# All x and the shared weights loaded first, and wide tiles loaded in rows of 2 KB

### Which function is being tuned?

```python
# x: (4, 512, 256); A = -exp(A_log)
xp = einsum('bld,pd->blp', x, W_x)              # 64 for delta, 16 for B, 16 for C
delta = softplus(einsum('blr,dr->bld', xp[..., :64], W_dt) + b_dt)
A_bar = exp(einsum('bld,dn->bldn', delta, A))
Bx = einsum('bld,bln->bldn', delta, B) * x[..., None]
h = A_bar[t] * h + Bx[t];  y[t] = einsum('bdn,bn->bd', h, C[t])   # over the 512 steps
x = layernorm(x + y + x * D)
# x as 2048 tokens of 256
logits = x @ router_w;  top 2 of 8 experts, scores = softmax(top logits)
out = sum over the two of score * (silu(x @ w1_gate[e]) * (x @ w1_up[e])) @ w2[e]
shared = (silu(x @ w_gate) * (x @ w_up)) @ w_down
x = layernorm(x + out + shared)
```

### Which lines change?

Three things are changed, all in what SyncE issues. All four batches of x, the shared expert's gate and up weights (`wgu`) and its down weights (`wd`) are issued at the very beginning, each batch of x with a semaphore of its own, and the first batch in two halves; before, these loads stood among the wide loads of the first quads. The kept rows lie in DRAM as in SBUF, [128 partitions, 512 steps], stored by one transfer for both halves of the channels instead of eight of 32 rows (the first batch: by one instead of four). A wide tile still comes in four transfers of 256 KB, but each now fills one group's column of all 128 partitions with rows of 2 KB, where each before filled every fourth partition with rows of 8 KB.

```diff
-    dd_d = nc.dram_tensor("delta_rows", [NB, 2, DT, 4, GC, 4, L], F32).ap()
+    dd_d = nc.dram_tensor("delta_rows", [NB, 2, DT, P, L], F32).ap()
...
-        x_in = sem("x_in")
+        x_in = [sem(f"x_in{b}") for b in range(NB)]
+        first_x_in = sem("first_x_in")
...
         def kept_with(m):
-            return 64 * (1 + DT * m)
+            return 16 * (1 + m)
...
-                    pe.wait_ge(x_in, 16 * (m + 1))
+                    pe.wait_ge(first_x_in if m == 0 else x_in[m], 16)
                     w = shared_banks[USES[m, name][0]] if piece == "1" else fill(m, name)
                     for k in (int(piece),) if piece else range(DT):
+                        if m + k == 1:
+                            pe.wait_ge(x_in[m], 16)
...
             sp.dma_start(pk[:, :], A["pack"]).then_inc(packed, 16)
-            sp.dma_start(xT[:, :, 0:L], A["xT"][:, :, 0:L]).then_inc(x_in, 16)
+            sp.dma_start(xT[:, 0, 0:L], A["xT"][:, 0, 0:L]).then_inc(first_x_in, 16)
+            sp.dma_start(xT[:, 1, 0:L], A["xT"][:, 1, 0:L]).then_inc(x_in[0], 16)
             sp.dma_start(sel[:, :, :], A["sel"]).then_inc(sel_in, 16)
             sp.dma_start(lower_raw[:, :, :], A["lower"]).then_inc(lower_in, 16)
+            sp.dma_start(wg_raw[:, :, :, :], A["wgu"]).then_inc(shared_in, 16)
+            for b in range(1, NB):
+                sp.dma_start(xT[:, :, b * L:(b + 1) * L], A["xT"][:, :, b * L:(b + 1) * L]).then_inc(x_in[b], 16)
+            sp.dma_start(wd[:, :, :], A["wd"]).then_inc(down_in, 16)
             sp.dma_start(tok[:, :, :], A["tok"]).then_inc(tok_in, 16)

             def rows_to(m, what, dt, done):
-                for q in range(4):
-                    sp.dma_start(dd_d[m, what, dt].rearrange("k c q l -> q (k c) l")[q],
-                                 (rel_of(m), lnt)[what][32 * q:32 * q + 32, dt, :]).then_inc(done, 16)
+                sp.dma_start(dd_d[m, what, dt], (rel_of(m), lnt)[what][:, dt, :]).then_inc(done, 16)

             def keep(m, what):
                 sp.wait_ge((delta_ready, dx_ready)[what], m + 1)
-                for dt in range(DT):
-                    rows_to(m, what, dt, kept[what])
+                sp.dma_start(dd_d[m, what].rearrange("k p l -> p k l"),
+                             (rel, lnt)[what][:, :, :]).then_inc(kept[what], 16)
...
                 p = place(what, k)[1]
-                rows = dd_d[b, what, c // 4, c % 4].rearrange("c q l -> c (q l)")
-                for j in range(4):
-                    sp.dma_start(wide[what][p][j::4, :, :].rearrange("p q l -> p (q l)"),
-                                 rows[j::4, :].unsqueeze(0).to_broadcast([NS, 2, 4 * L])
+                for q in range(4):
+                    r = 32 * q + GC * (c % 4)
+                    sp.dma_start(wide[what][p][:, q, :],
+                                 dd_d[b, what, c // 4][r:r + GC, :].unsqueeze(0).to_broadcast([NS, GC, L])
                                  ).then_inc(wide_in[what][p], 16)
...
-            def load_x(b):
-                sp.wait_ge(x_in, 16 * b)
-                sp.dma_start(xT[:, :, b * L:(b + 1) * L], A["xT"][:, :, b * L:(b + 1) * L]).then_inc(x_in, 16)
-
-            load_x(1)
...
-                if k == 4:
-                    sp.dma_start(wg_raw[:, :, :, :], A["wgu"]).then_inc(shared_in, 16)
                 if k == 5:
-                    sp.dma_start(wd[:, :, :], A["wd"]).then_inc(down_in, 16)
...
                 if k == 7:
                     keep(1, 1)
-                    load_x(2)
-                    load_x(3)
```

More of the change, by code:

```diff
@@ L696, in prep @@
                     if m == 1:
-                        se.wait_ge(first_kept[1], 64)
+                        se.wait_ge(first_kept[1], 16)
                     w = filled(se, m, name)
@@ L1024, in _ @@
                in1=rw[:, :, 0, :].bitcast(F32), op=ALU.subtract).then_inc(dconst, 1)
-            ve_.wait_ge(x_in, 16)
+            ve_.wait_ge(first_x_in, 16)
+            ve_.wait_ge(x_in[0], 16)
             for dt in range(DT):
@@ L1220, in post @@
                     po.wait_ge(delta_ready, m + 1)
-                    po.wait_ge(x_in, 16 * (m + 1))
+                    po.wait_ge(x_in[m], 16)
                     alone(po)
@@ L1319, in load_wide @@
                 if b == 0 and c < 4:
-                    sp.wait_ge(first_kept[what], 64)
+                    sp.wait_ge(first_kept[what], 16)
                 else:
```

### Where does the old version spend its time?

How to read it: one execution, slowest core, us unless ns; L and a number is a source line. 1 busy time by engine, 2 the same in 40 slices (tenths; PEclk the granted TensorE clock), 3 DMA queues, 4 the chain that set the end, 5 groups by cost and what they waited for, 6 DMA issues and landing times.

```text
span 621.8 us, 8067 instructions
## 1 busy us (share of the span) xinstructions
PE 472.9 (76%) x1950; PEld 318.7 (51%) x1950; DVE 421.3 (68%) x571; ACT 236.7 (38%) x402; POOL 295.7 (48%) x258
## 2 busy tenths in 40 slices
PE   4881333666988969779597999889999999999600
PEld 1320000234535645356454778678888888888500
DVE  0698584899999999999989488644344444444235
ACT  3547422851449414445144343422223222222104
POOL 0265764983796837975368140023333333333315
PEclk9565566696998968989689999999999999999855
DMA  2599989999999997998963953577777777767393
GB/s 87 140 294 333 328 267 256 253 253 307 251 286 260 267 244 205 269 267 237 324 188 119 405 172 99 189 171 169 156 176 171 162 170 165 173 157 157 64 278 135
DMA packets 73932, 133.71 MB, mean 215 GB/s; under 512 B 14480, under 2 KB 54544, under 8 KB 64784
## 3 DMA queue, kind: packets, MB, share of 16 engines
q1 hardware_dynamic: 66736, 123.85, 69.8%
q0 software_dynamic: 7152, 9.34, 8.2%
HBM read 105.47 MB, written 31.24 MB: 220 GB/s over the span
## 4 chain that ended last, share of the span: by engine, by line
PE 34%; DMA 5%; POOL 5%; issue 3%; DVE 3%; ACT 1%; POOLq 0%; DVEq 0%; SPq 0%; ACTq 0%
PE bank L637 15%; PE bank L656 10%; PE bank L556 4%; PE bank L567 3%; POOL hc L1260 2%; DMA abp<-act_quarters 2%; DMA act_quarters<-ab 2%; PE bank L620 1%; POOL slots L1245 1%; DMA fin<-acc_rows 1%; DMA acc_rows<-ob,lst 1%; POOL fin_rs L1197 1%; DVE aT L1148 1%; PE bank L504 0%; DVE wide_dx L892 0%
## 5 line engine op out<-in xcount | busy, mean ns | idle before, releaser
L1260 POOL TENSOR_TENSOR hc<-h,cc 128x512 f32<-128x512 f32 x128 | 161.2, 1276 | 117.4 <-DVE h L909 84.6
L909 DVE TENSOR_TENSOR_SCAN h<-bank,wide_dx 128x512 f32<-128x512 f32 x128 | 151.1, 1211 | 6.4 <-ACT bank L786 2.8
L637 PE MATMUL bank<-w,xbT 128*128 x468 | 117.6, 400 | 1.6 <-DVE ab L1138 0.9
L786 ACT ACTIVATE bank<-wide_delta,aneg 128x512 f32<-128x512 f32 x120 | 80.1, 688 | 64.8 <-DVE h L909 52.6
L637 PEld LDWEIGHTS bank<-w,xbT 128*128 128x128 f32 x468 | 85.2, 188 | 18.9 <-issue 2.3
L892 DVE TENSOR_TENSOR wide_dx<-wide_dx,bank 128x2048 f32<-128x2048 f32 x31 | 70.6, 2277 | 21.9 <-DMA wide_dx<-delta_rows 21.7
L1148 DVE STREAM_TRANSPOSE aT<-abp 128x512 f32<-128x512 f32 x38 | 41.8, 1101 | 57.6 <-DMA abp<-act_quarters 54.6
L656 PE MATMUL bank<-w,aT 128*128 x312 | 75.7, 387 | 4.6 <-DVE aT L1148 4.4
L1283 POOL DMA_INDIRECT acc_rows<-ob,lst x20 | 31.2, 1560 | 94.8 <-ACT ob L854 91.0
L656 PEld LDWEIGHTS bank<-w,aT 128*128 128x128 f32 x312 | 59.9, 193 | 15.8 <-issue 6.4
L556 PE MATMUL bank<-xhi,wg_hi 128*128 128x512 f32 x128 | 49.0, 467 | 24.6 <-DVE act L991 18.0
(11 more groups left out here) (146 smaller groups left out, 526.3 us busy)
## 6 DMA issues: line engine op xcount, KB each, us to landing
wide_dx<-delta_rows SPq DMA_DIRECT2D x124, 256.0 KB, 6.2
wide_delta<-delta_rows SPq DMA_DIRECT2D x120, 256.0 KB, 5.8
act_quarters<-ab SPq DMA_DIRECT2D x38, 256.0 KB, 2.8
abp<-act_quarters SPq DMA_DIRECT2D x38, 256.0 KB, 2.9
w<-in_w SPq DMA_DIRECT2D x6, 1024.0 KB, 9.4
xb<-slots SPq DMA_DIRECT2D x39, 128.0 KB, 2.2
w_raw<-in_w SPq DMA_DIRECT2D x8, 512.0 KB, 6.2
odd_rows<-in_empty SPq DMA_DIRECT2D x1, 2176.0 KB, 19.3
```

Of the source, the lines that this page charges most:

```text
L637: mm = nc.tensor.matmul(dst[i % 2][:, :], xbT[:, i % 2, x, k, :], w1_flat[:, ds(base + ((w * DT + k) * 2 + half) * INTER, INTER)], start=( ...
L786: act_(decay, delta, ACT.Exp, scale=aneg[:, n:n + 1]).then_inc(decay_ready, 1)
L909: nc.vector.tensor_tensor_scan(out=h[:, n % 4, :], data0=da[(NG * b + n) % 3][:, :], data1=wide[1][(NG * b + n) // 4 % RING][:, n % 4, :], ...
L1260: po.tensor_tensor(out=hc[:, n % 8, :], in0=h[:, n % 4, :], in1=cc[:, b % 2, :], op=ALU.mult).then_inc(hc_ready, 1)
```

### What were the times without the change?

| what | value |
|---|---|
| time, median of 3 runs | 629.49 us (625.3 to 629.91) |
| profiled execution | 623.61 us, its span 621.8 us |
| TensorE busy | 472.9 us (76%) |
| VectorE busy | 421.3 us (68%) |
| GpSimd busy | 295.7 us (48%) |
| ScalarE busy | 236.7 us (38%) |
| DMA | 133.71 MB, mean 215 GB/s |
| wide_dx and wide_delta loads | 124 and 120 of 256 KB each |
| first and last scan of a group begin | 23.9 and 335.2 us |

### What was predicted before the run?

The prediction took the DMA engines to set the pace in the scan's first two batches and VectorE in later ones. Of 21.7 us waiting some 9 stay, so 629.5 - 13 = 616.5 us; predicted 617 us, range 603 to 646.

### Faster or slower?

Change in run time: -2.7%.

With the change the kernel takes 609.78 us (median of 4 runs, 608.13 to 614.05) against 629.7 us before; the ratio of the runs is 0.9725, with a 95% interval of 0.9684 to 0.9766, so that about 17 us (15 to 20) are saved. The kernel before varies from 620 to 634 us between executions, and every ratio here compares the faster executions of either kernel, so it is not always the quotient of the medians beside it. The profiled execution took 609.64 us, its span 607.8 us, which is 14.0 us less than the span of the profile before.

The account below looks back on a forecast made before the run.

Parts of the forecast that it names:

- The forecast's mechanism: Scan of the first two batches: 4.7 million bytes move from full DMA engines into 12 us of idle DMA; about 13 us saved.
- some 9 of the 21.7 us of waits: First seven quads: tiles take 8.2 us against VectorE's 7.1 us; about 1.2 us per quad stays idle.
- The queue's stand: DMA queue in the first two batches: the 9.9 us wait of the last x load for the one before goes too.
- the forecast had 14, at 336 GB/s: First two batches: the moved 4.7 million bytes took 14 us of full DMA time at 336 GB/s.
- the rate of 2 KB rows: Wide loads: four times as many rows of 2 KB were assumed to move at the rate of 8 KB rows.
- a lower rate: Scan: at 220 GB/s a quad takes 10.1 us against 8.8; 31 us more, less the 13: about 647 us.
- a higher rate of the rows: Scan: a higher rate would give the other 9 us of waiting back, about 608 us.
- The later batches: Later batches are VectorE's, busy 58.6 of 60 us; everything behind the scan shifts along with the 13 us saved.

### Why was the prediction right: full DMA engines were relieved of 4.7 MB?

**The cause.** The first batch of the scan lasted as long as its transfers: the DMA engines' busy share over its 70.57 us was 0.97, while VectorE had 48 us of work. The loads of x and of the shared expert's weights, 4.7 MB, lay in the middle of them, while the DMA engines moved nothing from 8 to 20 us. Moved there, with x's first batch in two halves ahead of them, they held nothing up: those 12 us now carry 343 GB/s, and the first kept rows still go out at 19.4 us (19.8 before). Between VectorE's first multiplication on a loaded tile and the first one of batch 1, the second batch (this is the stretch meant below), the volume fell from 21.1 to 16.1 MB at nearly the same rate (299 and 291 GB/s), and the time from 70.57 to 55.42 us, with the same 48 us of VectorE's work. With these loads moved alone, and the kept rows and wide tiles as before, the kernel took 611.21 us (ratio 0.9764, interval 0.9668 to 0.986), against 609.78 us for the whole change and 629 us before. The forecast's mechanism was right; its sizes were off, as follows.

**The waiting that stayed.** The forecast saw that VectorE would wait for tiles even then: two tiles of a quad take 8.2 us at 256 GB/s, VectorE's work on it 7.1 us, and from this it put some 9 of the 21.7 us of waits as staying. Its own terms differ by 1.1 us, which is 7.5 us over seven quads and not 9. 6.5 us stayed (8.1 us with the loads moved alone), so 15.2 us of waiting went instead of 13. That the sum comes this close is partly luck, since two of its sizes were off in opposite directions: a quad's transfers came to 2.3 MB (16.1 MB over seven quads, kept rows included) instead of 2.1, and ran at 291 GB/s instead of 256, which makes 7.9 us, 0.8 us over VectorE's 7.1, and 5.6 us over seven quads. The 256 GB/s was one reading: a second profile of the kernel before showed 317 GB/s in the very place where the first showed 256.

**The queue's stand.** In the kernel before the last x load waited until the one before it had landed, and the queue stood 9.9 us. The forecast counted this stand as going too, without a price of its own. With only this chain removed, the stretch became 3.0 us shorter, about the DMA time that had been empty. Of the 15.15 us some 12 are left for the 4.7 MB themselves, an estimate by difference; the forecast had 14, at 336 GB/s. How the 12 us divide is not settled: with the weights alone moved, 3.1 of the 4.7 MB, and the chain left, the stretch became 5.2 us shorter and the kernel took 620.96 us against 628.87 us. By difference the x loads and their chain, a third of the bytes, were worth the larger part, but x was not moved alone.

**What the rows did.** The forecast took the rate of 2 KB rows to be that of 8 KB rows, and named a lower rate as the strongest way to a slower kernel. No gain showed, and no loss clear of the spread. With the rows and the kept layout changed alone the kernel took 631.98 us, ratio 1.011 with an interval of 0.9997 to 1.0223, and VectorE waited 19.6 us for tiles. So the measured 609.78 us, though close to the 608 us that the forecast gave for a higher rate of the rows, was not reached that way. The rates from 106 to 116 us, all with full DMA engines, were 274, 277 and 306 GB/s in three kernels with 2 KB rows, and 256, 269, 290, 299 and 317 GB/s in five profiles with 8 KB rows: the row size is lost in the spread. The Trainium skill ("DMA: Bandwidth & Descriptors", section Specifications) puts the smallest transfer at full line rate at 512 B; rows of 2 KB lie above it. The runs agree in so far as the rates with rows of 2 KB (274 to 306 GB/s) lie within those with rows of 8 KB (256 to 317 GB/s).

**The later batches.** They were forecast to be VectorE's, so that the gain would be carried through and not grow. That is what the traces show: VectorE is busy 57.7 of 60 us from 160 to 220 us (58.6 before), and of 15.6 us won up to batch 1 there are 14.6 at the last scan and 14.0 at the end.

**The term that was left out.** The forecast had 12.5 us (629.5 to 617); by the ratio of the runs 17 us are saved (15 to 20), and the medians differ by 19.9 us. One part that was left out lies ahead of the scan: x's first batch now comes in two halves, and TensorE begins at 4.69 us instead of 7.2 to 7.3 us; the halves were not tried alone. In the first profile of the kernel before this was nearly hidden (0.5 us), since four of its matmuls happened to take 1.98 us; against the second profile, where they took 3.78 us as they do after the change, it is 2.1 us. Against that second profile 18.1 us are won up to batch 1 and 22.1 us in all. The other 4 us, 2 in the later batches, where one wait for TensorE took 3.25 us in that profile, and 2 behind the scans, stand in the slower execution of the kernel before and not in the faster one; the kernel with the weights alone moved had the same wait (3.28 us), and whether the change makes it rarer was not tried.

### What carries over to other kernels?

Where a stretch is as long as its transfers, count its bytes: whatever is loaded there and needed only later belongs into a stretch in which the DMA engines idle, if it is through before the transfers that the start waits for, and does not delay the loads that the first work needs. A wait of the issuing queue for one load, only to keep another in order, emptied the engines here for about 3 us; a semaphore for each load avoids it. A rate read from one stretch of one profile is one draw: read it from several, or from the whole stretch, before a bound is built on it.

### What did the runs show of the hardware that was not expected?

The same wide loads, with the same rows of 8 KB and full DMA engines, moved 256 GB/s from 106 to 116 us in one execution of the kernel before and 317 GB/s in the other; why, no run here tells. The loads of distinct data at the beginning of the kernel after were faster than any of the eight readings of wide loads from 106 to 116 us (256 to 317 GB/s), in which each byte of the source is read 16 times. Two stretches of that beginning (length, busy us of TensorE, its weight loads, VectorE, ScalarE and GpSimd, granted TensorE clock, DMA share, GB/s):

```profile
8.00:12.00 4.00, 3.32 (x5) 1.17 (x4) 0.00 (x0) 1.20 (x3) 0.00 (x0) 1.00 0.95 402
12.00:16.00 4.00, 4.00 (x5) 1.16 (x4) 0.00 (x0) 3.51 (x7) 0.00 (x0) 1.00 1.05 402
```

With little but x, the gate and up weights and the down weights in the queue, the engines moved 402 GB/s.

A load that was issued first could still land later when others were issued behind it; one profile shows it. With the weights alone moved to the beginning, x's first batch was still issued before them, in one piece, but TensorE, which waits for it, began at 8.62 us, against 6.74 to 7.44 us in the four profiles with nothing moved. In two halves, with the moved loads behind them, TensorE began on the first half at 4.69 us and on the second at 6.88 us.

The same four matmuls of 64 rows by 512 columns, begun at about 11.6 us, took 1.98 us in the first profile of the kernel before and 3.78 us in the second. Over the eight profiles of this case they took 1.98 us in two, this first one and that of the rows changed alone, and 3.78 us in six. In those two the granted clock fell in the stretch from 12 to 16 us, during which TensorE was busy throughout in both, and stood at 0.50 (1.2 GHz) from 16 us on; in the other six it stayed at 1.00 (2.4 GHz) up to 24 us. The first and then the second profile of the kernel before:

```profile
12.00:16.00 4.00, 4.00 (x8) 1.15 (x6) 0.00 (x0) 3.23 (x6) 0.00 (x0) 0.81 0.00 0
16.00:20.00 4.00, 1.10 (x3) 0.63 (x3) 1.57 (x3) 3.95 (x6) 0.00 (x0) 0.50 0.00 0
```

```profile
12.00:16.00 4.00, 4.00 (x5) 1.37 (x5) 0.00 (x0) 1.74 (x3) 0.00 (x0) 1.00 0.00 0
16.00:20.00 4.00, 3.19 (x4) 0.66 (x2) 0.00 (x0) 3.94 (x7) 0.00 (x0) 1.00 0.00 0
```

So the faster matmuls went with the lower granted clock behind them; why one execution takes the one way and not the other, no run here tells.
